# Four edits in a chained network kernel: the experts' biases, a raw-fed MLP, the quantiser's bounds, and the order of a spread

## The chip, the cores and the metric

The kernel runs on the eight cores of one Trainium2 chip. Each core takes one image of the batch (16 x 16 positions, 96 channels) through all four layers; the cores exchange nothing. The metric is the time of one execution in device microseconds, that of the slowest core. All times below are of one core, in microseconds from the start of the span.

## What is computed

Four layers on `x` of shape (8, 16, 16, 96). Cut to what the change touches:

```python
# layer 1 (second layer), after its convolution part
x  = x + (mixed @ w_out + b_out)
h2 = layernorm(x, n2_g, n2_b)
x  = x + gelu(h2 @ w1 + b1) @ w2 + b2
# layer 2: attention on layernorm(t) without gain or bias, then a binarised MLP
y  = q(h @ sign(W - mean(W)) + b)      # twice, Gelu between
#    q(y) = clip(y * 128 / (max|y| + 1e-5), -128 + 1e-5, 128 - 1e-5)
# layer 3: attention on layernorm(t), then four experts, two per token
masked = top2(softmax(x @ gate_w + gate_b)), normalised
out = sum_e masked[e] * (gelu(x @ w1[e] + b1[e]) @ w2[e] + b2[e])
```

Layer 0 (a Fourier layer with an MLP) is not changed. "Layernorm" subtracts the mean over the 96 channels and multiplies by `rstd`, the reciprocal root of variance plus epsilon.

## The kernel before

A core holds its 256 tokens as two halves of 128 partitions by 96 channels in `X`. Everything stays on the chip; `pack_*` are the inputs, loaded in ten pieces by one queue, `l3` as the last. Each engine has its own program, written out by hand, and runs it in order; semaphores tie them. What stands in an engine's program behind a waiting instruction waits with it. There is no scheduler: the order of the text is the order on the engine.

A norm (`norm`, line 927, its kinds named `L0A` to `MO`) goes: VectorE statistics (936, 939), POOL `rstd` (1318), VectorE `normed` (947), TensorE turns it (`turn`, 350), ScalarE copies half 0 and VectorE half 1 into `normed_t`. Meanwhile TensorE computes warm products on zeros (`keep_warm`, 340), as many as `NORM_WAIT` says.

The second layer's MLP is `mlp_products(1, L1B)`: six up products of the turned, normed input (390), three Gelus on ScalarE (`mlp_act`, 800), down products (398). Its input is `x_mixed` (1109). Ahead of it stands `centre_weights(1)` (383), which subtracts the channel mean from the second attention's weights by a product with `centre`; ScalarE copies the result back (`centred_weights`, 795). `centre_weights(0)` does so for the first attention.

The attentions (`attention`, `attention_dve`, `attention_act`) are fed with raw `X`: `turn_raw` (560) turns a half, ScalarE copies half 0 (869) and VectorE half 1 (1148) into `raw_t`; `spread_r` (568) spreads `rstd` over the partitions, ScalarE copies it to `r_wide` (872); `queries_keys` (575) makes the products, VectorE multiplies them by `r_wide` into `qk_t` (1152), then come the scores (597). ScalarE switches its function table to Exp ahead of that and back to Gelu behind it (`load_table`, 790: a table load and one activation on the small tile `idle`).

The quantiser (1224 to 1253): VectorE takes the largest absolute value, TensorE spreads it (681), VectorE reduces it to `gamma` (1204), makes two bounds `qtop`, `qlow` (1231, 1232), clips the first of four pieces `qy` (1235), makes `qunit` and `qscale` (1209, 1212), and clips the other three; ScalarE takes each piece through a Gelu with `qscale` as scale (913), TensorE multiplies (707). A second quantiser of the same kind follows.

The experts: `expert_up` (735), twelve Gelus (921), `expert_down` (744), VectorE adds each result times its gate to `X` (1302). The biases are added by one product: the gates are turned (751), copied by ScalarE (925), multiplied with `e_b2` (758) and added (1308).

## Time and profile before

| | |
|---|---|
| median of three runs | 98.07 us (97.90 to 98.49) |
| the profiled execution | 97.95 us |
| its span, from first to last instruction, slowest core | 96.2 us (other cores 95.3 to 96.1) |
| TensorE busy | 86.0 us, 89% |
| VectorE busy | 58.7 us, 61% |
| ScalarE busy | 42.7 us, 44% |
| POOL busy | 25.4 us, 26% |
| table loads of ScalarE | 5, 6.4 us together |
| granted TensorE clock, by core | 0.992 to 1.000 |

A busy share says little here: TensorE's 89% hold warm products too (43, 14.1 us), which are cover and not work. What counts is which engine ends last at each hand-over, and that stands in the chain of waits.

### The profile page before, as it was taken

The page shows a single profiled execution, that of the slowest core. Times are in us where ns is not written, and L with a number is a line of the kernel's source. Part 1 is how long each engine was busy: PE and PEld are TensorE (multiplying, and loading weights), DVE is VectorE, ACT ScalarE, POOL GpSimd, SP SyncE. Part 2 cuts the span into 40 slices and gives each one's busy share as a digit, 9 for nine tenths or more (in the row PEclk, how much of TensorE's full clock was granted, in tenths as well). Part 3 has the DMA queues.
Part 4 walks back from the last instruction along what each step waited for, and adds up shares of the span by engine and source line. Part 5 has one row for each costly group of instructions (what it writes and reads, how often), then busy time and mean ns, then how long its engine had stood idle before and what let it go on. Part 6 is the DMA issues. An engine that isn't in the chain of part 4 may idle for free.

```text
span 96.2 us, 1731 instructions; the slowest of 8 cores (95.3 to 96.2 us)
## 1 busy us (share of the span) xinstructions
PE 86.0 (89%) x610; PEld 60.6 (63%) x610; DVE 58.7 (61%) x202; ACT 42.7 (44%) x129; POOL 25.4 (26%) x56
## 2 busy tenths in 40 slices
PE   5969999999999998999789889799878988999990
PEld 2348465678479883975565557364546644999980
DVE  3428893585774577554998466839389837651241
ACT  4324363015620034581797830571269862556500
POOL 7412899250730134040002040002400204330000
PEclk9999999999999999999999999999999999999998
DMA  1989999984000000000000000000000000000001
GB/s 42 112 266 243 252 357 397 356 332 187 0 3 0 0 7 0 0 0 0 3 0 7 0 0 0 0 0 0 3 3 7 0 0 0 0 0 0 7 0 41
DMA packets 2052, 6.32 MB, mean 66 GB/s; under 512 B 490, under 2 KB 755, under 8 KB 1915
## 3 DMA queue, kind: packets, MB, share of 16 engines
q1 hardware_dynamic: 2025, 6.20, 21.7%
q8 instruction: 5, 0.08, 0.4%
q14 instruction: 4, 0.03, 0.1%
q10 hardware_dynamic: 18, 0.01, 0.0%
HBM read 6.10 MB, written 0.10 MB: 64 GB/s over the span
## 4 chain that ended last, share of the span: by engine, by line
PE 59%; DVE 14%; ACT 12%; DMA 5%; POOL 3%; issue 3%; SPq 0%; POOLq 0%; DVEq 0%
ACT probs L895 10%; PE psum L744 6%; DMA pack_dft_sb<-pack_dft 5%; PE psum L735 4%; PE psum L511 4%; PE psum L340 3%; PE psum L390 3%; POOL rstd L1318 3%; PE psum L630 3%; PE psum L398 3%; DVE normed L947 3%; PE psum L409 2%; PE psum L350 2%; PE psum L419 2%; PE psum L429 2%
## 5 line engine op out<-in xcount | busy, mean ns | idle before, releaser
L1318 POOL TENSOR_TENSOR rstd<-moments,exponent 128x1 f32<-128x1 f32 x18 | 9.9, 559 | 34.6 <-DVE moments L939 14.7
L340 PE MATMUL psum<-warm 128*64 128x512 bf16 x43 | 14.1, 452 | 1.0 <-POOL warm L1329 1.0
L895 ACT ACTIVATE probs<-psum,nmax 128x128 f32<-128x128 f32 (+1 forms) x24 | 9.7, 427 | 4.2 <-DVE nmax L1170 4.2
L340 PEld LDWEIGHTS psum<-warm 128*64 128x64 bf16 x43 | 4.6, 126 | 7.1 <-issue 4.1
L1170 DVE TENSOR_REDUCE nmax<-psum 128x1 f32<-128x128 f32 (+1 forms) x24 | 6.7, 349 | 1.6 <-PE psum L597 1.6
L790 ACT ACT_TABLE_LOAD x5 | 6.4, 1283 | 1.5 <-PEq L1496 1.4
L921 ACT ACTIVATE hidden<-psum,pack_l_sb 128x256 f32<-128x256 f32 x12 | 5.2, 470 | 3.5 <-PE psum L735 2.0
L621 PE MATMUL psum<-ident,probs 128*128 128x128 f32 x36 | 5.9, 288 | 0.7 <-ACT probs L895 0.5
L744 PE MATMUL psum<-pack_l_sb,hidden 128*128 128x96 f32 x48 | 6.0, 275 | 0.0
L744 PEld LDWEIGHTS psum<-pack_l_sb,hidden 128*128 128x128 f32 x48 | 5.8, 192 | 0.2
L1387 POOL COPY rec_wide<-rec 128x64 f32<-128x64 f32 (+1 forms) x6 | 1.4, 254 | 16.4 <-DVE rec L1183 16.4
L1353 POOL TENSOR_TENSOR by_im<-pack_w_sb,spectrum_im 96x576 f32<-96x576 f32 (+1 forms) x4 | 5.0, 1258 | 2.8 <-ACT spectrum_im L818 2.5
L597 PE MATMUL psum<-qk_t 32*128 32x128 f32 (+1 forms) x48 | 4.3, 365 | 1.6 <-DVE qk_t L1163 1.3
L1302 DVE SCALAR_TENSOR_TENSOR X<-psum,gates,X 128x96 f32<-128x96 f32 x8 | 2.4, 317 | 5.1 <-PE psum L744 5.0
L621 PEld LDWEIGHTS psum<-ident,probs 128*128 128x128 f32 x36 | 3.8, 141 | 2.7 <-ACT probs L895 1.9
L1177 DVE COPY probs_t<-psum 128x384 f32<-128x384 f32 x10 | 5.1, 541 | 0.6 <-PE psum L621 0.6
L895 ACT ACTIVATION_READ_ACCUMULATOR probs<-psum,nmax 128x1 f32 x24 | 5.1, 212 | 0.0
L735 PE MATMUL psum<-normed_t,pack_l_sb 96*128 96x256 f32 x18 | 4.5, 388 | 0.0
L1012 DVE TENSOR_TENSOR by_re<-pack_w_sb,psum 104x576 f32<-104x576 f32 (+1 forms) x5 | 4.2, 868 | 0.4 <-DMA pack_w_sb<-pack_w 0.4
L350 PE MATMUL psum<-ident,normed 128*96 128x128 f32 x10 | 3.1, 309 | 1.5 <-DVE normed L947 1.4
L597 PEld LDWEIGHTS psum<-qk_t 32*128 32x128 f32 x48 | 2.3, 183 | 3.0 <-DVE qk_t L1163 2.1
L511 PE MATMUL psum<-tap_w,pieces 97*128 97x192 f32 x24 | 4.2, 330 | 0.0
(207 smaller groups left out, 178.7 us busy)
## 6 DMA issues: line engine op xcount, KB each, us to landing
pack_l_sb<-pack_l SPq DMA_DIRECT2D x1, 1754.0 KB, 17.2
pack_l_sb<-pack_l SPq DMA_DIRECT2D x1, 837.5 KB, 11.1
pack_w_sb<-pack_w SPq DMA_DIRECT2D x3, 234.0 KB
pack_l_sb<-pack_l SPq DMA_DIRECT2D x1, 674.5 KB, 13.2
pack_w_sb<-pack_w SPq DMA_DIRECT2D x1, 468.0 KB
pack_l_sb<-pack_l SPq DMA_DIRECT2D x1, 385.0 KB, 9.4
pack_m_sb<-pack_m SPq DMA_DIRECT2D x1, 337.5 KB, 9.5
pack_dft_sb<-pack_dft SPq DMA_DIRECT2D x1, 295.0 KB, 4.9
```

The costliest lines, as they stand in the source:

```text
L340: mm(psum[0:WARM, bank, :], warm[:, :], warm[:, :].unsqueeze(1).broadcast_to([P, 512 // WARM, WARM]), start=True, stop=True)
L511: ins = mm(psum[:, PIECE_BANKS[k], 0:INNER], pieces[:, k, dy:dy + HH, :].rearrange("p y x -> p (y x)"), tap_w[:, k, dy, :], start=(dy == 0 ...
L597: ins = mm(psum[:, SCORE_BANKS[h], cols], qk_t[rows, u, 0, half(part_of)], qk_t[rows, u, 1, moving], start=False, stop=(part_of > 0))
L621: ins = nc.tensor.transpose(psum[:, PROBS_TURN[h], half(n)], probs[:, h, half(n)], ident)
L735: mm(psum[:, n % EUP_BANKS, 0:TOK], e_w1[:, e, half(k)], normed_t[:, :], start=True, stop=True).then_inc(eup_filled, 1)
L744: ins = mm(psum[:, edown_bank(e, t), 0:C], hidden[:, e, k, half(t)], e_w2[:, e, k, :], start=(k == 0), stop=(k == HT - 1))
L790: nc.scalar.activation(idle[:, 1:2], idle[:, 0:1], f)
L895: ins = nc.scalar.activation(probs[:, h, cols], psum[:, SCORE_BANKS[h], cols], ACT.Exp, bias=nmax[:, t, h:h + 1], accum_out=prob_sums[:, t ...
L921: nc.scalar.activation(hidden[:, e, k, :], psum[:, n % EUP_BANKS, 0:TOK], ACT.Gelu, bias=e_b1[:, e, k:k + 1]).then_inc(ehidden_ready, 1)
L1170: ins = nc.vector.tensor_reduce(nmax[:, t, h:h + 1], psum[:, SCORE_BANKS[h], cols], AX.X, ALU.max, negate=True)
L1177: nc.vector.tensor_copy(probs_t[:, h, :], psum[:, PROBS_TURN[h], 0:BLOCKS]).then_inc(probs_dve, 1)
L1318: nc.gpsimd.tensor_tensor(rstd[:, l, t:t + 1], moments[:, l, t, 1:2], exponent[:, t:t + 1], ALU.pow).then_inc(rstd_ready, 1)
```

## The change

Four edits.

1. The experts' biases: `e_b2` comes as rows spread over the partitions, and VectorE adds each expert's bias times its gate to `X`, two additions for each, placed behind the experts' own additions as `BIASES_BEHIND` says. The turned gates and the bias product go.
2. The second layer's MLP: `w1` is multiplied by the centring matrix scaled with the gain, once, early (`centred_mlp`), and the norm's bias goes into `b1_c`. The up products take the raw, turned `x_mixed`; VectorE multiplies them by the spread `rstd` into `up_scaled`, and the Gelu reads that. The centring of the second attention's weights moves from ahead of this MLP to behind the second quantiser's spread, and that of the first attention, on ScalarE, behind the column sums.
3. The quantiser's bounds and unit come from one VectorE operation with a row of three factors.
4. In the second attention the spread of `rstd` of half 1 stands between the two products of that half.

```diff
+BIASES_BEHIND = {0: (0, 1), 1: (2,), 2: (3,)}
...
-NORM_WAIT = {L0B: 3, L1A: 2, L1M: 6, L1B: 2, A2: 3, F2: 0, A3: 4, MO: 5}
+NORM_WAIT = {L0B: 3, L1A: 0, L1M: 6, A2: 3, F2: 0, A3: 4, MO: 5}
...
-           "e_b1": NE * HT, "e_b2": C, "e_w1": NE * HID, "e_w2": NE * HT * C},
+           "e_b1": NE * HT, "e_b2": NE * C, "e_w1": NE * HID, "e_w2": NE * HT * C},
...
-            def mlp_products(m, l):
-                w1, _, w2 = mlp[m]
+            def mlp_up(l):
                 def up(k, t):
-                    signalled(mm(psum[:, MLP_UP + k, half(t)], w1[:, half(k)], normed_t[:, half(t)], start=True, stop=True),
+                    signalled(mm(psum[:, MLP_UP + k, half(t)], mlp[0][0][:, half(k)], normed_t[:, half(t)], start=True,
+                                 stop=True), t, up_filled)
+                by_halves(l, UP_FIRST, up, UP_REST)
+            def centred_mlp():
+                pe.wait_ge(centre_scaled, 1)
+                mm(psum[0:C, W1_BANK, 0:HID], centre_g[:, :], mlp[1][0], start=True, stop=True).then_inc(w1_filled, 1)
+            def raw_mlp_up():
+                def turn_mixed(t):
+                    pe.wait_ge(x_mixed_ready, t + 1)
+                    nc.tensor.transpose(psum[0:C, MRAW_BANKS[t], 0:P], x_mixed[:, t, :], ident).then_inc(mraw_filled, 1)
+                def spread_r(t):
+                    pe.wait_ge(rstd_ready, HALVES * L1B + t + 1)
+                    bank, cols = MR_SPOTS[t]
+                    nc.tensor.transpose(psum[:, bank, cols], rstd[:, L1B, t:t + 1].broadcast_to([P, P]), ident
+                                        ).then_inc(mr_filled, 1)
+                def up(k, t):
+                    signalled(mm(psum[:, MLP_UP + k, half(t)], w1_c[:, half(k)], mixed_raw[:, half(t)], start=True, stop=True),
                               t, up_filled)
-                by_halves(l, UP_FIRST, up, UP_REST)
+                turn_mixed(0)
+                for k in range(HT):
+                    ins = mm(psum[:, B1_BANK, k:k + 1], mlp[1][0][:, half(k)], affine[L1B][1], start=True, stop=True)
+                ins.then_inc(b1_filled, 1)
+                turn_mixed(1)
+                pe.wait_ge(mraw_copied, 1)
+                for k in range(HT):
+                    up(k, 0)
+                pe.wait_ge(b1_ready, 1)
+                spread_r(0)
+                pe.wait_ge(mraw_copied, 2)
+                for k in range(HT - 1):
+                    up(k, 1)
+                spread_r(1)
+                up(HT - 1, 1)
+                add_residual(MLP_DOWN, UP_CONV, start=True)
+            def mlp_down(m):
+                w2 = mlp[m][2]
...
-            mlp_products(0, L0B)
+            mlp_up(L0B)
+            mlp_down(0)
+            centred_mlp()
             centre_weights(0)
             turn(L1A)
-            pe.wait_ge(w_centred, 1)
...
-            keep_warm(2, idle_bank[L1A])
+            keep_warm(2, PIECE_BANKS[1])
+            pe.wait_ge(w1_centred, 1)
...
+            pe.wait_ge(w_centred, 1)
...
-            pe.wait_ge(moments_ready, HALVES * (L1M + 1))
-            centre_weights(1)
-            turn(L1B, (MLP_DOWN, UP_CONV))
-            pe.wait_ge(w_centred, 2)
-            mlp_products(1, L1B)
+            raw_mlp_up()
+            mlp_down(1)
...
-                def queries_keys(t):
+                def queries_keys(t, between=None):
                     turned(t, l)
                     for j in range(2):
+                        if j and between:
+                            between(t)
...
-                spread_r(1)
-                queries_keys(1)
+                if a:
+                    queries_keys(1, spread_r)
+                else:
+                    spread_r(1)
+                    queries_keys(1)
...
             spread(1, QSPREAD_BANKS[1])
-            keep_warm(5, 4)
+            centre_weights(1)
+            keep_warm(3, 4)
+            pe.wait_ge(w_centred, 2)
...
-            def turn_gates():
-                pe.wait_ge(gate_step, GATE_STEPS)
-                for t in range(HALVES):
-                    ins = nc.tensor.transpose(psum[0:NE, GATE_BANK, half(t)], gates[:, t, :], ident)
-                ins.then_inc(gates_t_filled, 1)
-            def gate_bias():
-                pe.wait_ge(gates_turned, 1)
-                for t in range(HALVES):
-                    ins = mm(psum[:, GATE_BANK, C * t:C * t + C], gates_t[:, half(t)], part("l3", "e_b2", NE),
-                             start=True, stop=True)
-                ins.then_inc(gate_bias_filled, 1)
             for e in range(NE):
                 if e + 1 < NE:
                     expert_up(e + 1)
-                if e == 1:
-                    turn_gates()
                 expert_down(e)
-                if e == 2:
-                    gate_bias()
...
-                    act.wait_ge(up_filled, HT * m + k + 1)
-                    nc.scalar.activation(hidden[:, 0, k, :], psum[:, MLP_UP + k, 0:TOK], ACT.Gelu,
-                                         bias=mlp[m][1][:, k:k + 1]).then_inc(hidden_ready, 1)
+                    if m:
+                        act.wait_ge(up_scaled_ready, k + 1)
+                        nc.scalar.activation(hidden[:, 0, k, :], up_scaled[:, k, :], ACT.Gelu, bias=b1_c[:, k:k + 1]
+                                             ).then_inc(hidden_ready, 1)
+                    else:
+                        act.wait_ge(up_filled, k + 1)
+                        nc.scalar.activation(hidden[:, 0, k, :], psum[:, MLP_UP + k, 0:TOK], ACT.Gelu,
...
-            centred_weights(0)
+            nc.scalar.activation(centre_g[:, :], part("l1", "centre", C), ACT.Copy, scale=affine[L1B][0]).then_inc(centre_scaled, 1)
+            act.wait_ge(w1_filled, 1)
+            nc.scalar.activation(w1_c[:, :], psum[0:C, W1_BANK, 0:HID], ACT.Copy).then_inc(w1_centred, 1)
...
+            centred_weights(0)
...
-            centred_weights(1)
-            turned_half(L1B)
+            for t in range(HALVES):
+                act.wait_ge(mraw_filled, t + 1)
+                nc.scalar.activation(mixed_raw[:, half(t)], psum[0:C, MRAW_BANKS[t], 0:P], ACT.Copy).then_inc(mraw_copied, 1)
+            for t, (bank, cols) in enumerate(MR_SPOTS):
+                act.wait_ge(mr_filled, t + 1)
+                nc.scalar.activation(mixed_r[:, half(t)], psum[:, bank, cols], ACT.Copy).then_inc(mr_copied, 1)
             mlp_act(1)
...
                 act.wait_ge(qclipped, n + 1)
                 nc.scalar.activation(qh[:, k, cols], qy1[:, k, cols], ACT.Gelu, scale=qscale[:, 0:1]).then_inc(qh_ready, 1)
+            centred_weights(1)
             act.wait_ge(pack_loaded["l3"], 16)
...
-                if n == 2 * HT:
-                    act.wait_ge(gates_t_filled, 1)
-                    nc.scalar.activation(gates_t[:, :], psum[0:NE, GATE_BANK, 0:TOK], ACT.Copy).then_inc(gates_turned, 1)
...
-            norm(L1B, lambda t: x_mixed[:, t, :], to_normed, add_mixed, add_bias)
-            turned_half(L1B)
+            for t in range(HALVES):
+                add_mixed(t)
+                nc.vector.bn_stats(stats[:, L1B, t, 0:6], x_mixed[:, t, :]).then_inc(stats_ready, 1)
+                dve.wait_ge(stats_ready, HALVES * L1B + t + 1)
+                nc.vector.bn_aggr(moments[:, L1B, t, :], stats[:, L1B, t, :]).then_inc(moments_ready, 1)
+            add_bias(range(HALVES))
+            dve.wait_ge(b1_filled, 1)
+            nc.vector.tensor_tensor(b1_c[:, :], psum[:, B1_BANK, 0:HT], mlp[1][1], ALU.add).then_inc(b1_ready, 1)
...
+            dve.wait_ge(mr_copied, HALVES)
+            for k in range(HT):
+                dve.wait_ge(up_filled, HT + k + 1)
+                nc.vector.tensor_tensor(up_scaled[:, k, :], psum[:, MLP_UP + k, 0:TOK], mixed_r[:, :], ALU.mult
+                                        ).then_inc(up_scaled_ready, 1)
...
-            nc.vector.tensor_scalar(qtop[:, :], gamma[:, 0:1], QEPS, CLIP / QB, ALU.add, ALU.mult)
-            nc.vector.tensor_scalar(qlow[:, :], gamma[:, 0:1], QEPS, -CLIP / QB, ALU.add, ALU.mult).then_inc(qbounds, 1)
+            dve.wait_ge(qfactors_ready, 3)
+            nc.vector.scalar_tensor_tensor(qbound[:, :], gamma[:, 0:1].broadcast_to([P, 3]), QEPS, qfactors[:, :], ALU.add,
+                                           ALU.mult).then_inc(qbounds, 1)
             dve.wait_ge(qbounds, 1)
-            for n, (k, cols) in enumerate(QH_PIECES):
-                nc.vector.tensor_scalar(qy1[:, k, cols], psum[:, QUP_BANKS[k], cols], qtop[:, :], qlow[:, :], ALU.min, ALU.max
-                                        ).then_inc(qclipped, 1)
-                if n == 0:
-                    scale_unit(0)
+            nc.vector.reciprocal(qscale[:, 0:1], qbound[:, 2:3]).then_inc(qscaled, 1)
+            for k, cols in QH_PIECES:
+                nc.vector.tensor_scalar(qy1[:, k, cols], psum[:, QUP_BANKS[k], cols], qbound[:, 0:1], qbound[:, 1:2],
+                                        ALU.min, ALU.max).then_inc(qclipped, 1)
...
+            e_b2 = part("l3", "e_b2").rearrange("p (e c) -> p e c", e=NE)
...
-                        dve.wait_ge(e_added, HALVES * (e - 1) + t + 1)
+                        dve.wait_ge(e_bias_added, HALVES * BIASES_BEHIND[e - 1][-1] + t + 1)
                     nc.vector.scalar_tensor_tensor(X[:, t, :], psum[:, edown_bank(e, t), 0:C],
                                                    gates[:, t, e:e + 1], X[:, t, :], ALU.mult, ALU.add
                                                    ).then_inc(e_added, 1)
-                if e == 2:
-                    dve.wait_ge(gate_bias_filled, 1)
-                    dve.wait_ge(e_added, HALVES * (e + 1))
-                    nc.vector.tensor_tensor(X[:, :, :], psum[:, GATE_BANK, 0:HALVES * C].rearrange("p (t c) -> p t c", t=HALVES),
-                                            X[:, :, :], ALU.add).then_inc(x_updated, 1)
-                    dve.wait_ge(x_updated, HALVES * UP_A3 + 1)
+                for b in BIASES_BEHIND.get(e, ()):
+                    for t in range(HALVES):
+                        dve.wait_ge(e_added, HALVES * e + t + 1)
+                        if b != BIASES_BEHIND[e][0]:
+                            dve.wait_ge(e_bias_added, HALVES * (b - 1) + t + 1)
+                        nc.vector.scalar_tensor_tensor(X[:, t, :], e_b2[:, b, :], gates[:, t, b:b + 1], X[:, t, :],
+                                                       ALU.mult, ALU.add).then_inc(e_bias_added, 1)
...
+            for n, factor in enumerate((CLIP / QB, -CLIP / QB, 1.0 / QB)):
+                nc.gpsimd.memset(qfactors[:, n:n + 1], factor).then_inc(qfactors_ready, 1)
```

The instructions as they stand on the engines, from just behind the products with `scaled_out` in the second layer to the first masks of the attention, on TensorE (`w_c` is `w1_c`). Before:

```order
L383 MATMUL psum<-pack_l_sb 96x480
L340 MATMUL psum<-warm 64x512 x2
L350 MATMUL psum<-ident,normed 96x128
L377 MATMUL psum<-X,ident 128x96 x2
L350 MATMUL psum<-ident,normed 96x128
L390 MATMUL psum<-normed_t,pack_l_sb 128x128 x6
L398 MATMUL psum<-pack_l_sb,hidden 128x96 x6
L549 MATMUL psum<-mask_b,ident_b 128x384 x2
```

and now:

```order
L412 MATMUL psum<-ident,x_mixed 96x128
L426 MATMUL psum<-pack_l_sb 128x1 x3
L412 MATMUL psum<-ident,x_mixed 96x128
L421 MATMUL psum<-mixed_raw,w_c 128x128 x3
L417 MATMUL psum<-ident,rstd 128x128
L421 MATMUL psum<-mixed_raw,w_c 128x128 x2
L417 MATMUL psum<-ident,rstd 128x128
L421 MATMUL psum<-mixed_raw,w_c 128x128
L386 MATMUL psum<-X,ident 128x96 x2
L447 MATMUL psum<-pack_l_sb,hidden 128x96 x6
L596 MATMUL psum<-mask_b,ident_b 128x384 x2
```

One product with `pack_l_sb` of 480 columns (`centre_weights(1)`) and the warm products are gone; turns, small bias products and spreads lie among the up products. On ScalarE, from the quantiser's Gelus to the second attention, before:

```order
L913 ACTIVATE qh<-qy,qscale 128x128 x2
L913 ACTIVATE qh<-qy,qscale 128x256 x2
L790 ACT_TABLE_LOAD
L790 ACTIVATE idle<-idle 128x1
L869 ACTIVATE raw_t<-psum 96x128
L872 ACTIVATE r_wide<-psum 128x128 x2
```

and now:

```order
L960 ACTIVATE qh<-qy,qscale 128x128 x2
L960 ACTIVATE qh<-qy,qscale 128x256 x2
L830 ACTIVATE pack_l_sb<-psum 96x480
L825 ACT_TABLE_LOAD
L825 ACTIVATE idle<-idle 128x1
L916 ACTIVATE raw_t<-psum 96x128
L919 ACTIVATE r_wide<-psum 128x128 x2
```

The copy of the centred weights (96x480) now stands ahead of the table load. On TensorE, at the same place, before:

```order
L340 MATMUL psum<-warm 64x512 x2
L681 MATMUL psum<-ident,qmax 128x128
L340 MATMUL psum<-warm 64x512 x5
L549 MATMUL psum<-mask_b,ident_b 128x384 x2
L560 MATMUL psum<-ident,X 96x128
L549 MATMUL psum<-mask_b,ident_b 128x384 x2
```

and now:

```order
L349 MATMUL psum<-warm 64x512 x2
L733 MATMUL psum<-ident,qmax 128x128
L392 MATMUL psum<-pack_l_sb 96x480
L349 MATMUL psum<-warm 64x512 x3
L596 MATMUL psum<-mask_b,ident_b 128x384 x2
L607 MATMUL psum<-ident,X 96x128
L596 MATMUL psum<-mask_b,ident_b 128x384 x2
```

The product of 480 columns stands between the second spread (`qmax`) and three warm products, where five stood. In the experts, on TensorE, the two turns of `gates` and the two products with `gates_t` are gone, and on VectorE this stands at the program's end:

```order
L1359 SCALAR_TENSOR_TENSOR X<-psum,gates,X 128x96 x2
L1367 SCALAR_TENSOR_TENSOR X<-pack_l_sb,gates,X 128x96 x4
L1359 SCALAR_TENSOR_TENSOR X<-psum,gates,X 128x96 x2
L1367 SCALAR_TENSOR_TENSOR X<-pack_l_sb,gates,X 128x96 x2
L1359 SCALAR_TENSOR_TENSOR X<-psum,gates,X 128x96 x2
L1367 SCALAR_TENSOR_TENSOR X<-pack_l_sb,gates,X 128x96 x2
L1359 SCALAR_TENSOR_TENSOR X<-psum,gates,X 128x96 x2
```

where each line that reads `pack_l_sb` is a bias addition.

## Rows read from the trace of the kernel before

**Rows 1.** The page, its fourth part: shares of the chain by engine.

```profile
PE 59%; DVE 14%; ACT 12%; DMA 5%; POOL 3%; issue 3%; SPq 0%; POOLq 0%; DVEq 0%
```

**Rows 2.** Chain of waits, experts: start us, us, engine and line, count.

```profile
87.63 0.22 PE psum L751 x2
...
91.80 0.61 PE psum L758 x4
92.41 1.52 PE psum L744 x12
...
93.96 0.32 DVE X L1302
```

**Rows 3.** Timeline, quantiser: start us, us, engine line operation, idle before.

```profile
60.18 0.15 DVE L1231 TENSOR_SCALAR qtop<-gamma 128x1 f32<-128x1 f32 x1
...
60.76 0.14 DVE L1209 TENSOR_SCALAR qunit<-gamma 128x1 f32<-128x1 f32 x1
60.94 0.16 DVE L1212 RECIPROCAL qscale<-qunit 128x1 f32<-128x1 f32 x1
61.02 0.39 DVE L1235 TENSOR_SCALAR qy<-psum,qtop,qlow 128x128 f32<-128x128 f32 x1
...
61.33 0.99 DVE L1235 TENSOR_SCALAR qy<-psum,qtop,qlow 128x256 f32<-128x256 f32 x2
...
61.90 0.51 ACT L913 ACTIVATE qh<-qy,qscale 128x256 f32<-128x256 f32 x1
```

**Rows 4.** Timeline, second layer's MLP, all engines.

```profile
36.26 0.29 DVE L1109 SCALAR_TENSOR_TENSOR x_mixed<-psum,rstd,shift 128x96 f32<-128x96 f32 x1
...
37.00 0.39 DVE L1116 TENSOR_TENSOR X<-x_mixed,pack_l_sb 128x96 f32<-128x96 f32 x2
37.16 0.63 POOL L1318 TENSOR_TENSOR rstd<-moments,exponent 128x1 f32<-128x1 f32 x1 [0.19 <-DVE moments L939]
...
38.63 1.58 PE L390 MATMUL psum<-normed_t,pack_l_sb 96*128 96x128 f32 x12
...
39.58 1.20 ACT L800 ACTIVATE hidden<-psum,pack_l_sb 128x256 f32<-128x256 f32 x3 [1.09 <-PE psum L390]
```

**Rows 5.** Timeline, start of the second attention, all engines.

```profile
66.80 0.28 PE L560 MATMUL psum<-ident,X 128*96 128x128 f32 x1
...
67.37 0.28 PE L568 MATMUL psum<-ident,rstd 128*128 128x128 f32 x1
67.68 0.28 ACT L872 ACTIVATE r_wide<-psum 128x128 f32<-128x128 f32 x1 [1.02 <-PE psum L568]
...
67.91 0.32 PE L568 MATMUL psum<-ident,rstd 128*128 128x128 f32 x1 [0.26 <-POOL rstd L1318]
...
68.78 0.42 DVE L1152 TENSOR_TENSOR qk_t<-psum,r_wide 128x256 f32<-128x256 f32 x1 [0.37 <-PE psum L575]
```

**Rows 6.** Timeline, second quantiser to the attention, ScalarE and TensorE's warm products.

```profile
62.88 1.28 ACT L790 ACT_TABLE_LOAD   x1
...
64.17 0.20 ACT L790 ACTIVATE idle<-idle 128x1 f32<-128x1 f32 x1
64.33 1.27 PE L340 MATMUL psum<-warm 128*64 128x512 bf16 x5
...
66.38 0.27 ACT L869 ACTIVATE raw_t<-psum 96x128 f32<-96x128 f32 x1 [2.01 <-PE psum L560]
```

**Rows 7.** Timeline, experts, VectorE: second addition of the third expert.

```profile
91.84 0.32 DVE L1302 SCALAR_TENSOR_TENSOR X<-psum,gates,X 128x96 f32<-128x96 f32 x1 [0.35 <-PE psum L744]
```

**Rows 8.** Timeline, `centre_weights(1)` and the copy of its result.

```profile
35.74 0.97 PE L383 MATMUL psum<-pack_l_sb 96*96 96x480 f32 x2
...
36.75 0.57 ACT L795 ACTIVATE pack_l_sb<-psum 96x480 f32<-96x480 f32 x1 [1.80 <-PE psum L383]
```

**Rows 9.** TensorE at the start (timeline), and by stretch: us, busy (count) per engine, PEclk.

```profile
0.99 4.47 PE L340 MATMUL psum<-warm 128*64 128x512 bf16 x10 [0.99 <-POOL warm L1329]
...
64.00:70.00 6.00, 5.45 (x40) 2.88 (x39) 3.55 (x14) 1.19 (x5) 1.65 (x3) 1.00 0.01 1
```

More of the change, by code:

```diff
@@ L204, in build_program @@
         cmp_a, cmp_b = sb("cmp_a", [P, HALVES, NE * NE]), sb("cmp_b", [P, HALVES, NE * NE])
-        gates, gates_t = sb("gates", [P, HALVES, NE]), sb("gates_t", [NE, TOK])
+        gates = sb("gates", [P, HALVES, NE])
         warm = sb("warm", [P, WARM], BF16)
@@ L243, in build_program @@
         out_scaled, sums_filled, sums_copied = sem("out_scaled"), sem("sums_filled"), sem("sums_copied")
+        centre_scaled, w1_filled, w1_centred, b1_filled, b1_ready = (
+            sem(n) for n in ("centre_scaled", "w1_filled", "w1_centred", "b1_filled", "b1_ready"))
+        mraw_filled, mraw_copied, mr_filled, mr_copied = sem("mraw_filled"), sem("mraw_copied"), sem("mr_filled"), sem("mr_copied")
+        up_scaled_ready = sem("up_scaled_ready")
         x_biased_ready, shift_ready, x_mixed_ready = sem("x_biased_ready"), sem("shift_ready"), sem("x_mixed_ready")
@@ L284, in build_program @@
         EUP_BANKS, GATE_BANK = 3, 7
+        W1_BANK, B1_BANK = 5, 4
+        MRAW_BANKS, MR_SPOTS = (2, 3), ((4, half(0)), (2, half(2)))
         edown_bank = lambda e, t: EUP_BANKS + HALVES * (e % 2) + t
         w_out = part("l1", "w_out", C).rearrange("p (k c) -> p k c", k=2)
-        turn_banks = {L0B: MLP_TURN, L1A: (2, 3), L1B: MLP_TURN, A2: (2, 3), F2: (2, 3), A3: (2, 3), MO: (2, 3)}
+        turn_banks = {L0B: MLP_TURN, L1A: (2, 3), A2: (2, 3), F2: (2, 3), A3: (2, 3), MO: (2, 3)}
         QUP_BANKS, QDOWN_BANK, QSPREAD_BANKS = (6, 7, 0), 1, (5, 3)
@@ L798, in mlp_act @@
                 for k in range(HT):
-                    act.wait_ge(up_filled, HT * m + k + 1)
-                    nc.scalar.activation(hidden[:, 0, k, :], psum[:, MLP_UP + k, 0:TOK], ACT.Gelu,
-                                         bias=mlp[m][1][:, k:k + 1]).then_inc(hidden_ready, 1)
+                    if m:
[5 more added lines that the diff above has]
+                        nc.scalar.activation(hidden[:, 0, k, :], psum[:, MLP_UP + k, 0:TOK], ACT.Gelu,
+                                             bias=mlp[m][1][:, k:k + 1]).then_inc(hidden_ready, 1)
             act.dma_start(pack["taps"][:, :], pack_d["taps"]).then_inc(pack_loaded["taps"], 16)
@@ L1483 @@
                     "b_proj": rows(a["L3_attn_b_proj"]), "gate_w": a["L3_ffn_gate_w"], "gate_b": rows(a["L3_ffn_gate_b"]),
-                    "e_b1": a["L3_ffn_b1"].reshape(NE, HT, P).transpose(2, 0, 1).reshape(P, -1), "e_b2": a["L3_ffn_b2"],
+                    "e_b1": a["L3_ffn_b1"].reshape(NE, HT, P).transpose(2, 0, 1).reshape(P, -1), "e_b2": rows(a["L3_ffn_b2"]),
                     "e_w1": a["L3_ffn_w1"].transpose(1, 0, 2).reshape(C, -1),
```

18 lines of the change are left out of this document (10 added, 8 removed).

## The prediction

> **What bounds the kernel now.** I read the chain of waits first, because the kernel is one long dependence chain on one core: TensorE holds 59% of it, VectorE 14%, ScalarE 12%, and the four engines hand over every few tenths of a microsecond [rows 1]. So each edit is priced where it touches that chain. I then read the chain in four stretches and the timeline beside it, to see what the engine that isn't on the chain is doing. In the experts (83 to 94 us) the chain is TensorE alone, product after product without a gap: the gates' turn takes 0.22 us of it, the bias product 0.61 us, and then the last expert's down products and one VectorE addition end the program [rows 2]. In the quantiser it is VectorE: bounds, one clipped piece, the scale, two more pieces, and only then ScalarE's third piece [rows 3]. In the second layer's MLP it goes from `x_mixed` over `rstd` and the normalised, turned input to six up products and three Gelus [rows 4]. Ahead of the last attention it goes through POOL's `rstd` and two copies of ScalarE [rows 5]. The reader should see in [rows 6] that ScalarE is idle there: its switch from Gelu to Exp starts at 62.88, right behind the last Gelu of the quantiser, and the first thing it owes anybody is the copy at 66.38, 2.01 us after the switch is over.
>
> **Experts' bias.** TensorE loses two turns (0.22) and two bias products (0.61) [rows 2]. TensorE has no gap on either side, so both come off the chain: -0.83 us. ScalarE loses a copy of the turned gates. VectorE loses one addition and gains eight of `X`, each about 0.32 us, the price of its `X` update [rows 2, 7]. Six of the eight lie behind the first two experts, where VectorE waits for TensorE. The last two lie between the third and the fourth expert: the second addition of the third expert ends at 91.84 + 0.32 = 92.16 before the change [rows 7], at 91.94 without the turns; two bias additions bring VectorE to 92.6. The last expert's products run from 92.41 to 93.93 before, from 91.58 to 93.10 now [rows 2]; their first half is filled in the middle, at about 92.35. The first half's addition is delayed by 0.25 and over at 92.9, the second's, which ends the program, by nothing. If that cover were gone, it would cost 0.32 us per addition. The `l3` pack grows by 288 columns of 128 rows, 147 KB; it is the last load in its queue, and with the change nothing reads it before the second attention's weights, behind the quantiser, so I price it at nothing.
>
> **Quantiser's bounds.** Before: bounds issued from 60.18, then the first piece, unit 60.76, reciprocal 60.94, second piece 61.02, third 61.33 [rows 3]. Now one operation at 60.18 gives both bounds and the unit, the reciprocal follows it after the 0.18 us which a dependent operation stands behind a small one (60.76 to 60.94), so at 60.36; the first piece 0.08 behind it (60.94 to 61.02), at 60.44; the second 0.31 later (61.02 to 61.33), at 60.75; the third at 61.06. The third piece is what ScalarE starts on at 61.90 and TensorE waits for. It comes 0.27 earlier: -0.27 us.
>
> **The second attention's centred weights, moved.** `centre_weights(1)` and its copy leave the wait ahead of the MLP and now stand behind the second `spread`. TensorE's side is covered: the product takes 0.97 us [rows 8] and takes the place of two of five warm products (1.27 us for five, [rows 6]), while VectorE still computes the scale; three warm products at 0.25 bring it to 66.05. ScalarE's side is not. In order on its queue now stand: last Gelu of the quantiser, the copy of the weights, the table switch, the `idle` activation, the copy of `raw_t`. The switch can't start before the copy, and the copy waits for the product. In the old run's times: product 64.33 to 65.30, copy 0.57 [rows 8] to 65.91, switch 1.28 to 67.21, idle activation 0.20 [rows 6] to 67.42. So `raw_t` of half 0 is copied at 67.42 where it was at 66.38: 1.04 us late. Queued behind it are TensorE's turn of half 1 (66.80 becomes 67.83), then `r_wide` of half 0: its spread stands 0.57 behind that turn, its copy 0.31 behind the spread, so 68.71 for 67.68. Of half 1, before, the chain came over POOL's second `rstd` to a spread at 67.91 and two products; now `rstd` is long there, and what is late is TensorE: spread of half 0 at 68.40, first product 68.60, spread of half 1 at 68.84, second product, and the copy of `r_wide` 69.17 to 69.45. `qk_t` of half 1 starts at 69.48 where it was 68.78 [rows 5]: +0.70 us. The slack of about 0.35 that POOL gave absorbs the rest. The new order of spread and product would bring some 0.2 us where `rstd` of half 1 comes last; with ScalarE late it brings nothing. Bounds: +0.35 if TensorE catches up better than by these rows, +1.04 if all of the delay goes through.
>
> The rows show a load of 1.28 us and an `idle` activation that starts 0.01 us behind it [rows 6]: nothing is seen between them. The Trainium skill (ScalarE: Activation LUTs, What ACT_TABLE_LOAD costs) puts a switch at about 2.66 us, the load and a drain of 1.38 us together. By that total the copy would come 1.38 us later still, and the sum would be about +1.0 us instead of -0.40.
>
> **Second layer's MLP.** What goes: one product with `centre`, two warm products, the normalisation, the turned input. What comes: three small products for the bias, two turns of `x_mixed`, two spreads of `rstd`, four ScalarE copies, and three VectorE passes of 128x256 between the up products and the Gelus. The gain is that the up products don't wait for `rstd`; the loss is that `rstd` still has to arrive ahead of the first Gelu, over three hops. Forward from [rows 4]: `x_mixed` of half 1 ends at 36.55; turned and copied (0.28 each [rows 5]) by 37.2. TensorE from about 36.65: the turn, three products of half 0 at 0.26 (1.58 for six), to 37.65; the bias is ready at 37.5, behind VectorE's `X` additions that end at 37.39; spread of half 0, two products, to 38.35; spread of half 1 (its `rstd` is there at 37.79) is filled at 38.64, copied at 38.96. VectorE's three passes, 0.45 apart (0.99 for two of that shape, [rows 3]), start at 39.00, 39.45, 39.90, the last ends at 40.32, and the last Gelu at about 40.83. Before it ended at 40.78 (39.58 + 1.20). So 0.0 us. Bounds: if the spread went at once when `rstd` is there, -0.5; if the three small products take 0.26 each and hold up the turn of half 1, +0.3. The four sign operations of VectorE (1.1 us) fit between 37.45 and 39.0; without that cover they would be on the chain.
>
> **First layer's side.** The product of `w1` (four fifths of the 0.97) comes ahead of `centre_weights(0)` and takes the place of two warm products; the turn of half 1, which the chain uses, needs its input only then. The `idle` cover moves, the chain doesn't: 0.0, at most +0.1.
>
> **Sum.** -0.83 - 0.27 + 0.70 + 0.0 + 0.0 = -0.40 us. The profiled execution took 97.95 us (its span is 96.2), 0.12 under the median of the runs, 98.07; so 97.55 against 97.95, or 97.67 against the median.
>
> **Rivals.** *The switch stays hidden* (0.13): the load is done ahead of the copy, or the copy comes early. For it: 2.01 us of idle ScalarE before. Against it: the switch stands behind the copy in ScalarE's order. It gives -1.10: 96.97. *The raw MLP pays* (0.20): TensorE is through the half-0 products before `rstd` of half 1 arrives, and the last Gelu ends 0.4 earlier. For it: `rstd` comes 0.5 us before I let its spread go. It gives -0.80: 97.27. *The raw MLP costs* (0.12): the small products and the waits on VectorE's queue put the first pass 0.35 later. It gives -0.05: 98.02. *TensorE's clock falls* (0.08), the one that ends slower: warm products go from five to three and TensorE now has nothing from about 66.9 to 67.8, where it was busy 5.45 of 6.00 us [rows 9]. Ten warm products at the program's start, after idleness, took 4.47 us, 0.43 apart, which is the 1.2 GHz level; five in this stretch 1.27 us, 0.22 apart, the 2.4 GHz level [rows 6, 9]. At the lower level each microsecond of TensorE on the chain costs 0.9 more; it decides from about 0.45 us of such work, and for 1.2 us of products between `raw_t` and the scores it gives +1.1, so +0.7 in all: 98.8. Against it: the granted clock was 1.00 over that stretch, and TensorE waited as often ahead of the first attention. *The switch costs more than its row* (0.03): a part of it is hidden in the 2.01 us of idle time. If that part is as long as the load's own row, 1.28 us, it gives +0.88: 98.95; it decides from 0.40 us. Against it: the `idle` activation runs right behind the load. This is the case that the skill's page above speaks for.
>
> **Chances.** The forecast holds with 0.44, its own range 97.3 to 98.0. With the rivals the range that leaves out 2 in 10 is 96.9 to 98.4: the hidden switch at the lower end, the costly MLP and a part of the price of a lower clock at the upper. About 1% is what a measurement can tell here, so faster means under 97.1: most of the hidden switch, a part of the raw MLP that pays in full, 0.20. Slower means over 99.05: part of the clock's case and of the costlier switch, and the full delay with a costly MLP, 0.07. Between: 0.73.
>
> **What would show it.** The switch at about 65.7 and `raw_t` of half 0 right behind it, about 1.0 us later against its turn than before; `qk_t` of half 1 after `r_wide`, not after `rstd`. The third quantiser piece 0.9 behind the bounds instead of 1.15. The experts' products from the first to the last without the 0.83. The last Gelu of the second MLP at 40.8. I am wrong if the switch starts ahead of the weights' copy, or if that Gelu moves by more than 0.3.

## The result, and the profile after

The changed kernel takes 97.02 us (median of four runs, 96.80 to 97.18) where the kernel before takes 98.17 us on the same chip. The ratio is 0.9885, its 95% interval 0.9853 to 0.9918: 1.15 us faster by the medians. The forecast was 0.40 us faster (97.7), the range 96.9 to 98.4. The time lies just inside the range, at its lower end, in the band of over 1% that had a chance of 0.20, and outside the likeliest case's own range of 97.3 to 98.0.

Cores start their inverse Fourier products, which stand behind the first loads, at different times (16.3 to 17.2 us before, 16.0 to 17.5 after), and from there on do the same work in the same time to 0.04 us. So I compare stages, not positions. Each mark is the start of an instruction in the timeline; the values are the middle of the eight cores, which agree to 0.04 us. A minus means that the kernel after is faster.

| stage, from start to start | before | after | forecast of the change | measured |
|---|---|---|---|---|
| inverse Fourier products to `x_mixed` of half 0 | 18.35 | 18.35 | 0.0 | 0.0 |
| to the table load behind the second MLP's Gelus | 5.30 | 5.02 | 0.0 | -0.28 |
| to the first `gamma` | 19.05 | 19.05 | 0.0 | 0.0 |
| to the second `gamma` | 4.58 | 4.34 | -0.27 | -0.24 |
| to the table load behind the last attention | 13.74 | 14.20 | +0.70 | +0.46 |
| to the experts' first Gelu | 4.73 | 4.73 | 0.0 | 0.0 |
| to VectorE's last addition | 11.05 | 10.05 | -0.83 | -1.00 |
| sum | | | -0.40 | -1.06 |

The stages give 1.06 us where the medians give 1.15; the difference is well inside the interval of the ratio, which reaches from 0.8 to 1.4 us.

The chain of waits of the kernel after, experts (columns as in [rows 2]):

```profile
85.23 1.31 PE psum L797 x12
86.55 1.32 PE psum L788 x6
87.87 1.31 PE psum L797 x12
89.18 1.32 PE psum L788 x6
90.51 2.67 PE psum L797 x24
93.17 0.03 issue
93.20 0.32 DVE X L1359
```

TensorE has nothing between its products now. VectorE's part of it, from the timeline: bias additions come in pairs of 0.54 us, 0.22 apart, and the last pair ends at 92.63, ahead of the last half's product; answers to [rows 7].

```profile
91.86 0.32 DVE L1359 SCALAR_TENSOR_TENSOR X<-psum,gates,X 128x96 f32<-128x96 f32 x1 [0.35 <-PE psum L797]
92.09 0.54 DVE L1367 SCALAR_TENSOR_TENSOR X<-pack_l_sb,gates,X 128x96 f32<-128x96 f32 x2
92.55 0.31 DVE L1359 SCALAR_TENSOR_TENSOR X<-psum,gates,X 128x96 f32<-128x96 f32 x1
...
93.20 0.32 DVE L1359 SCALAR_TENSOR_TENSOR X<-psum,gates,X 128x96 f32<-128x96 f32 x1 [0.34 <-PE psum L797]
```

The quantiser's timeline, beside [rows 3]: bounds at 60.20, reciprocal 60.40, first piece 60.48, the Gelus of ScalarE end 0.24 us earlier against `gamma`.

```profile
60.20 0.16 DVE L1288 SCALAR_TENSOR_TENSOR qbound<-gamma,qfactors 128x3 f32<-128x3 f32 x1
60.40 0.16 DVE L1291 RECIPROCAL qscale<-qbound 128x1 f32<-128x1 f32 x1
60.48 1.62 DVE L1293 TENSOR_SCALAR qy<-psum,qbound 128x128 f32<-128x128 f32 x4
60.97 1.67 ACT L960 ACTIVATE qh<-qy,qscale 128x128 f32<-128x128 f32 x4 [3.90 <-DVE qy L1293]
```

The second layer's MLP, timeline, beside [rows 4]. The reader should see that the `rstd` of half 1 is there at 38.11, its spread starts at 38.43 (behind TensorE's products), and the three passes of VectorE take 1.09 us together:

```profile
36.93 0.31 PE L412 MATMUL psum<-ident,x_mixed 128*96 128x128 f32 x1
...
37.48 0.63 POOL L1376 TENSOR_TENSOR rstd<-moments,exponent 128x1 f32<-128x1 f32 x1 [0.19 <-DVE moments L1171]
...
38.43 0.27 PE L417 MATMUL psum<-ident,rstd 128*128 128x128 f32 x1
...
38.74 0.28 ACT L910 ACTIVATE mixed_r<-psum 128x128 f32<-128x128 f32 x1 [0.28 <-PE psum L417]
...
39.05 1.09 DVE L1188 TENSOR_TENSOR up_scaled<-psum,mixed_r 128x256 f32<-128x256 f32 x3 [0.32 <-ACT mixed_r L910]
39.51 1.31 ACT L836 ACTIVATE hidden<-up_scaled,b_c 128x256 f32<-128x256 f32 x3 [0.49 <-DVE up_scaled L1188]
```

The start of the second attention, timeline, beside [rows 5, 6]. ScalarE's idle time has moved ahead of the weights' copy, and now TensorE waits for ScalarE's `raw_t` (0.79 us) where ScalarE had waited for TensorE (2.01 us). The last line holds both halves of `qk_t`: half 0 starts at 68.60 and half 1 at 69.02, right behind it, without idle time between them.

```profile
64.02 0.97 PE L392 MATMUL psum<-pack_l_sb 96*96 96x480 f32 x2
...
65.02 0.57 ACT L830 ACTIVATE pack_l_sb<-psum 96x480 f32<-96x480 f32 x1 [2.38 <-PE psum L392]
...
65.61 1.28 ACT L825 ACT_TABLE_LOAD   x1
...
66.90 0.20 ACT L825 ACTIVATE idle<-idle 128x1 f32<-128x1 f32 x1
67.01 0.25 ACT L916 ACTIVATE raw_t<-psum 96x128 f32<-96x128 f32 x1
...
67.41 0.29 PE L607 MATMUL psum<-ident,X 128*96 128x128 f32 x1 [0.79 <-ACT raw_t L916]
...
68.29 0.70 ACT L919 ACTIVATE r_wide<-psum 128x128 f32<-128x128 f32 x2 [1.03 <-PE psum L615]
...
68.60 0.85 DVE L1208 TENSOR_TENSOR qk_t<-psum,r_wide 128x256 f32<-128x256 f32 x2 [0.58 <-ACT r_wide L919]
```

### The profile page after: what moved, and what is told of

Same layout as the page of the kernel before. It is cut to its first block, busy times and chain, and to the rows that moved or that the text cites. A ratio compares the mean times of both kernels' runs of the same rounds, so it can differ in the third digit from the quotient of the medians.

```text
span 95.5 us, 1743 instructions; the slowest of 8 cores (94.0 to 95.5 us)
## 1 busy us (share of the span) xinstructions
PE 83.7 (88%) x608; PEld 59.7 (62%) x608; DVE 60.6 (63%) x208; ACT 43.6 (46%) x133; POOL 25.6 (27%) x59
## 4 chain that ended last, share of the span: by engine, by line
PE 55%; ACT 16%; DVE 11%; DMA 9%; issue 3%; POOL 2%; SPq 2%; DVEq 0%; POOLq 0%; ACTq 0%
ACT probs L942 10%; DMA pack_w_sb<-pack_w 9%; PE psum L797 6%; PE psum L788 4%; PE psum L560 4%; PE psum L447 3%; PE psum L682 3%; DVE normed L992 2%; POOL rstd L1376 2%; PE psum L646 2%; PE psum L478 2%; PE psum L349 2%; PE psum L576 2%; PE psum L398 2%; PE psum L537 2%
## 5 line engine op out<-in xcount | busy, mean ns | idle before, releaser
L349 PE MATMUL psum<-warm 128*64 128x512 bf16 x37 | 11.9, 446 | 1.0 <-POOL warm L1387 1.0
L349 PEld LDWEIGHTS psum<-warm 128*64 128x64 bf16 x37 | 4.0, 125 | 5.8 <-issue 2.9
L560 PEld LDWEIGHTS psum<-tap_w,pieces 97*128 97x128 f32 x24 | 3.9, 190 | 0.4 <-issue 0.4
```

What stands on the lines that cost most here:

```text
L349: mm(psum[0:WARM, bank, :], warm[:, :], warm[:, :].unsqueeze(1).broadcast_to([P, 512 // WARM, WARM]), start=True, stop=True)
L560: ins = mm(psum[:, PIECE_BANKS[k], 0:INNER], pieces[:, k, dy:dy + HH, :].rearrange("p y x -> p (y x)"), tap_w[:, k, dy, :], start=(dy == 0 ...
```

## The experiments

The theory after the profile: four independent terms that add up, and a late table switch that eats most of what two edits bring. The rival: the terms hang together, so that an edit alone brings something else.

**Experts' bias alone**, in the kernel before:

```diff
-                if e == 1:
-                    turn_gates()
-                if e == 2:
-                    gate_bias()
+                for b in BIASES_BEHIND.get(e, ()):
+                    ...
+                        nc.vector.scalar_tensor_tensor(X[:, t, :], e_b2[:, b, :], gates[:, t, b:b + 1], X[:, t, :], ...
```

> The kernel before with the first edit alone (experts' biases on VectorE). The forecast's term: TensorE loses 0.22 us of turns and 0.61 us of bias products. The profile of the whole change has the experts' stage 1.0 us shorter (first up product of the experts to VectorE's last addition), so there is 0.17 us more than the term. Theory A (the removal is all there is, and the bias product cost more than its own 0.61 because the products behind it started late): -0.9 to -1.05 us against before, ratio about 0.990, nothing else moved. Rival B (TensorE's saving is given back in VectorE's queue or by the longer load of the last pack): -0.5 us or less. Rival C (the single edit carries the whole measured gain of 1.15 us and the others cancel): -1.15 us.

Measured: 97.07 us against 98.11, ratio 0.9884 (0.9854 to 0.9914), 1.04 us faster. The experts' stage is 10.05 us, all others as before. So this edit alone is as fast as the whole change: the other three together bring 0.06 us by the stages.

**The bias product dropped**, turns and copy of the gates kept. The VectorE addition of its result goes as well, so this kernel's output lacks the biases of the experts' second layer:

```diff
-                if e == 2:
-                    gate_bias()
```

> The kernel before without the product of the turned gates with the experts' biases and without the addition of its result, so the biases of the second layer of the experts are left out of the output; the gates are still turned and copied. Theory A (the bias product cost TensorE more than the 0.61 us under its own name, since the products behind it took 1.52 us where such a set takes 1.31): the stage from the first Gelu of the experts to VectorE's last addition falls from 11.05 us to about 10.28 us, 0.77 us less, and what is left to the 10.05 of the first edit alone is the turns' 0.22. Rival B (the extra 0.17 us belongs to the turns, or to VectorE's addition behind the third expert): the stage falls by 0.61 us only, to 10.44.

Measured: 97.47 us against 98.00, ratio 0.9929 (0.9904 to 0.9953); the stage is 10.27 us. The product and the addition of its result cost 0.78 us of the stage, the turns 0.22. In the chain the last two sets of down products take 2.67 us here too, where they took 1.31 and 1.52 with the bias product of 0.61 between them [rows 2]:

```profile
87.84 0.22 PE psum L751 x2
88.06 1.31 PE psum L744 x12
89.38 1.32 PE psum L735 x6
90.70 2.67 PE psum L744 x24
```

The trace of the kernel before shows where the 0.78 us lie. Inside the down products and inside the bias product, one start on TensorE follows another by 0.11 us. At the step into the bias product the first two starts come 0.20 and 0.19 us behind the one ahead, and at the step out of it again 0.20 and 0.19. That is 0.33 us more than the four starts of the product would take at 0.11 each (0.45 us). So half of the extra stands in the product's own 0.61 us and half in the 1.52 us of the set behind it. In the kernel without the product all starts there are 0.11 apart.

**The bounds alone**, in the kernel before (the third edit's hunk as in the diff above):

> The kernel before with the third edit alone (the quantiser's bounds and unit in one operation). Theory A: the stage from one gamma to the next falls from 4.58 us to 4.34 us, -0.24 us, as in the profile of the whole change, and the total by the same (ratio about 0.9975). Rival B: ScalarE is the bound of the pieces and the total stays as it was, within 0.05 us.

Measured: 97.85 us against 98.11, ratio 0.9979 (0.9953 to 1.0004). The interval includes no change; the stage doesn't: 4.34 us for 4.58 on all eight cores, the other stages as before. The stage shows the 0.24, the total alone doesn't.

**The move alone**, in the kernel before:

```diff
-            pe.wait_ge(moments_ready, HALVES * (L1M + 1))
-            centre_weights(1)
             turn(L1B, (MLP_DOWN, UP_CONV))
-            pe.wait_ge(w_centred, 2)
...
-            keep_warm(5, 4)
+            centre_weights(1)
+            keep_warm(3, 4)
+            pe.wait_ge(w_centred, 2)
```

> The kernel before with one thing changed: the centring of the second attention's weights stands behind the second quantiser's spread (in bank 0, with three warm products for five), the MLP stays normed. Theory A (the copy of the weights holds the table switch back): ScalarE's table load starts about 1.1 us behind the second gamma where it started 1.6 us ahead of it, raw_t of half 0 comes about 0.9 to 1.05 us later, and the whole is slower by 0.45 to 0.7 us (ratio about 1.005 to 1.007), with nothing won ahead of the MLP. Rival B (the switch is hidden): within 0.1 us of before. Rival C (the product of 480 columns and the warm products in front of the second MLP were on its path): the stage from x_mixed to the last Gelu falls below 5.30 us and the total is faster.

Measured: 100.82 us against 98.11, ratio 1.0232 (1.0182 to 1.0282). That is none of the three. The switch costs what theory A says: 14.20 us for 13.74 in that stage, on all cores. But in the profiled execution two cores have a second loss, and it was not this execution alone: in six of the seven at least one core had a mean granted clock of 0.964 or 0.965, in the seventh one had 0.976. Some cores of the profiled execution:

```profile
core 4: 95.5 us, clock 0.992
core 5: 97.7 us, clock 0.983
core 6: 95.8 us, clock 1.000
core 7: 99.1 us, clock 0.965
```

Core 7 by stretches (columns as in [rows 9], PEclk is the seventh number of a line):

```profile
34.00:36.00 2.00, 2.00 (x16) 1.77 (x15) 1.72 (x8) 0.44 (x2) 0.43 (x1) 1.00 0.00 0
36.00:38.00 2.00, 0.78 (x4) 0.34 (x3) 1.69 (x9) 0.00 (x0) 1.18 (x2) 0.87 0.00 0
38.00:40.00 2.00, 2.00 (x12) 2.00 (x12) 0.98 (x4) 0.46 (x1) 0.00 (x0) 0.50 0.00 0
40.00:42.00 2.00, 2.00 (x11) 2.00 (x11) 0.53 (x4) 1.17 (x3) 0.00 (x0) 0.50 0.00 0
42.00:44.00 2.00, 2.00 (x12) 1.99 (x12) 0.58 (x3) 1.69 (x3) 0.04 (x1) 0.50 0.00 0
```

and its TensorE there:

```profile
37.66 0.45 PE L350 MATMUL psum<-ident,normed 128*96 128x128 f32 x1 [1.22 <-DVE normed L945]
...
38.91 2.78 PE L390 MATMUL psum<-normed_t,pack_l_sb 96*128 96x128 f32 x12
```

TensorE was idle for 1.22 us in front of the turn, and then ran with a granted clock of 0.50, the 1.2 GHz level: twelve records of the up products in 2.78 us for 1.58 [rows 4]. The stage from `x_mixed` to the table load is 6.74 us on core 7 and 6.52 on core 5, against 5.27 on the other six, which have the same idle time and no fall. The clock of core 7 was back at its full level at about 44.3 us, that of core 5 already at about 40.9.

**The move with its cover**: the same, with six warm products ahead of the MLP's turn.

```diff
-NORM_WAIT = {L0B: 3, L1A: 2, L1M: 6, L1B: 2, A2: 3, F2: 0, A3: 4, MO: 5}
+NORM_WAIT = {L0B: 3, L1A: 2, L1M: 6, L1B: 6, A2: 3, F2: 0, A3: 4, MO: 5}
```

> The kernel with the move alone, with six warm products ahead of the second MLP's turn instead of two. With the move alone two cores of the profile had a granted clock of 0.50 from about 38 to 45 us, behind 1.22 us of idle TensorE, and took 97.7 and 99.1 us; the other six took 95.4 to 96.4. Theory A (the product of 480 columns was also TensorE's cover, and its loss let the clock fall): with four more warm products, 0.9 us, all cores stay at a granted clock near 1.00, the stage from x_mixed to the last Gelu is 5.3 us on each of them, and the whole is slower than before by only the late switch, 0.46 us: about 98.5 us, ratio 1.005. Rival B (the clock falls for another reason, or some neighbour's): cores at 96.5 to 99 us with clocks of 0.96 to 0.98 stay in most executions, and the median stays above 100 us.

Measured: 98.62 us against 98.08, ratio 1.0043 (1.0020 to 1.0067), spans 96.1 to 96.5, clocks 0.994 to 1.000; stages 5.27 and 14.19. Theory A: four warm products bring the ratio from 1.0232 to 1.0043, and the late switch is left, 0.46 us. The wait ahead of the turn is 0.36 us here and 0.41 in the kernel before, where the product of 480 columns fills the time, against 1.22 with the move alone. On core 7, this kernel first, then the kernel before:

```profile
37.53 0.32 PE L350 MATMUL psum<-ident,normed 128*96 128x128 f32 x1 [0.36 <-DVE normed L945]
37.50 0.32 PE L350 MATMUL psum<-ident,normed 128*96 128x128 f32 x1 [0.41 <-DVE normed L947]
```

In one of twelve executions a core was still at 0.965, and the kernel before had two such in the 35 executions measured beside these two runs: the cover makes the fall rare, not impossible. Another of the twelve took 99.94 us on a core with a clock of 1.000; what held that one up, no trace shows.

**The MLP undone in the kernel after**, with the same cover (`NORM_WAIT[L1B]` 6):

> The kernel after with its MLP as before (normed input, no product of w1 with the centring matrix), with six warm products ahead of its turn; biases, bounds, the moved centring and the order of the spread as in the kernel after. Theory A (the raw feed is worth the 0.28 us that the stage from x_mixed to the last Gelu shows, 5.30 to 5.02): that stage is 5.27 to 5.30 us, all other stages are as in the kernel after, and the whole takes 0.25 to 0.3 us more than the kernel after, about 97.3 us, ratio 0.992. Rival B (the raw feed is worth nothing by itself and the 0.28 us came from the product of 480 columns that left): the stage is 5.0 to 5.1 us here too, and the whole as the kernel after.

Measured: 97.27 us against 98.08, ratio 0.9908 (0.9880 to 0.9936); the stage is 5.27 us, all others as in the kernel after. Theory A: against 5.02 the raw feed is worth 0.25 us. The other 0.03 of the 0.28 came with the move, which has 5.27 for 5.30 on its undisturbed cores.

So the terms add up by the stages: -1.00 for the biases, -0.24 for the bounds, +0.46 and -0.03 for the move, -0.25 for the raw feed, -1.06 together. Where they hang together is the clock: the move without its cover or the raw feed is the exception.

**The switch first**, in the kernel after:

```diff
             def attention_act(a, l):
-                load_table(ACT.Exp)
+                if not a:
+                    load_table(ACT.Exp)
...
+            load_table(ACT.Exp)
             centred_weights(1)
```

> The kernel after with ScalarE's switch to the Exp table ahead of the copy of the second attention's centred weights, nothing else moved. Theory A (the late switch is what the move costs, and the spread between the two products can only then pay): the table load starts right behind the quantiser's last Gelu, raw_t of half 0 follows TensorE's turn, qk_t of half 1 starts 4.1 to 4.2 us behind the second gamma (4.34 before, 4.80 after), and the whole is 0.45 to 0.67 us faster than the kernel after: 96.4 to 96.6 us against 97.02, ratio to before about 0.983. Rival B (the copy itself, not the switch, is late, or TensorE's wait for it is): less than 0.15 us faster than the kernel after.

Measured: 96.45 us against 98.11, ratio 0.9821 (0.9793 to 0.9849). The stage from the second `gamma` is 13.60 us: 0.60 less than in the kernel after, 0.14 less than before. ScalarE of core 0 (timeline): the load is over before the weights' copy can start.

```profile
62.69 1.28 ACT L825 ACT_TABLE_LOAD   x1
63.99 0.20 ACT L825 ACTIVATE idle<-idle 128x1 f32<-128x1 f32 x1
65.06 0.57 ACT L830 ACTIVATE pack_l_sb<-psum 96x480 f32<-96x480 f32 x1 [0.87 <-PE psum L392]
66.42 0.27 ACT L917 ACTIVATE raw_t<-psum 96x128 f32<-96x128 f32 x1 [0.80 <-PE psum L607]
```

**The switch first, with the old order of the spread**:

```diff
-                if a:
-                    queries_keys(1, spread_r)
-                else:
-                    spread_r(1)
-                    queries_keys(1)
+                spread_r(1)
+                queries_keys(1)
```

> The kernel with the switch first, with the spread of rstd of half 1 ahead of both products again, as before the change. Theory A (the new order pays where rstd of half 1 comes last, which it does once the switch is out of the way): the stage from the second gamma to the load behind the attention goes from 13.60 us to 13.74 us or a little more, and the whole is 0.14 us slower than with the new order. Rival B (the order makes no difference): 13.60 us, as with the new order.

Measured: 96.65 us against 98.08, ratio 0.9844 (0.9818 to 0.9870); the stage is 13.74 us. The new order is worth 0.14 us once the switch is out of the way. With the late switch it brings nothing, as the prediction said: the kernels of the move, without and with its cover, have the old order and take 14.20 and 14.19 us in this stage; the kernel after has the new order and takes 14.20. In the kernel with the move alone `r_wide` of half 1 is ready 0.24 us ahead of its use, and `qk_t` of half 1 starts when VectorE is through with half 0, with no idle time between them.

**The switch first and an earlier spread in the MLP**:

```diff
-                for k in range(HT - 1):
-                    up(k, 1)
+                up(0, 1)
                 spread_r(1)
-                up(HT - 1, 1)
+                for k in range(1, HT):
+                    up(k, 1)
```

> The kernel with the switch first, and in the raw-fed MLP the spread of rstd of half 1 behind the first up product of that half instead of the second. Theory A (the spread waits for TensorE, not for rstd, so TensorE's order is the MLP's bound): in the kernel after rstd of half 1 is there at 38.11 us and its spread starts at 38.43; one product earlier the spread comes 0.24 us earlier, and the stage from x_mixed to the last Gelu goes from 5.02 to 4.8 us, the whole to about 96.25 us. Rival B (the up product of half 1 that is now behind the spread, or ScalarE's copies, bounds the first VectorE pass): 5.02 us or more.

Measured: 96.04 us against 98.08, ratio 0.9794 (0.9764 to 0.9824), the fastest kernel of the study: 2.0 us under the kernel before. The stage is 4.79 us for 5.02. Against the kernel after, the stages give 0.83 us: 0.60 from the switch and 0.23 from the earlier spread. On core 0, whose `x_mixed` of half 0 starts at 35.38, the spread of half 1 comes 2.39 us behind it, where the kernel after has 2.61 (35.82 to 38.43):

```profile
37.77 0.28 PE L417 MATMUL psum<-ident,rstd 128*128 128x128 f32 x1
...
38.39 1.09 DVE L1190 TENSOR_TENSOR up_scaled<-psum,mixed_r 128x256 f32<-128x256 f32 x3
```

## Why the prediction was right, and where not

The direction and the range held; the likeliest case did not. It was 0.66 us short of the stages' sum, and nearly all of that lies in three terms, all of which erred the same way. That the time still fell inside the range, 0.1 us from its lower end, is in part luck: the range was laid out for other rivals, the hidden switch above all, and the switch was not hidden.

- *"TensorE has no gap on either side, so both come off the chain: -0.83 us."* Mis-sized: -1.00. The turns cost 0.22 as put. The bias product cost 0.78 and not the 0.61 under its own name in the chain: the set of down products behind it took 1.52 us where it takes 1.36 behind another set (2.67 - 1.31), and without the product that surplus is gone. I took the group's own piece and overlooked the longer piece behind it, which stood in the same rows. The cover on VectorE was right, to the 92.6 at which the bias additions end. The longer load was free, as priced.
- *"-0.27" for the quantiser.* -0.24. The reciprocal stands 0.20 behind the bounds, not 0.18, and the third piece 0.32 behind the second, not 0.31.
- *"+0.70" for the moved weights.* The mechanism was right, hop by hop, up to the last one: product, copy, load, `idle`, `raw_t`, turn of half 1, `r_wide` of half 0. The size was +0.46. Against the second `gamma` the product started 0.1 us sooner than the warm product's row let me think, and ScalarE's copy of `raw_t` overlapped the `idle` activation by 0.1; I had put the pieces end to end. Some 0.05 more went in the hops behind. The last hop was another: I had `qk_t` of half 1 wait for its copy of `r_wide`, but VectorE's `qk_t` of half 0 ended last there (68.60 and 0.42 us, with half 1 at 69.02). The slack was about as put: `raw_t` of half 0 came 0.84 late and `qk_t` of half 1 0.46, so 0.38 was absorbed where I had 0.35.
- *"So 0.0 us" for the MLP.* The step that failed by most: -0.28, of which 0.25 is the raw feed. I let TensorE take 1.70 us from the turn of half 1 to the spread of half 1; it took 1.50 (36.93 to 38.43), since the up products start 0.22 apart and the 0.26 that I used is their busy time shared out, with the last one's end in it. And I took VectorE's passes 0.45 apart from the quantiser's clipping; of this kind they come 0.33 apart (1.09 for three that last 0.42). Part of this was given back: the last Gelu ended 0.68 us behind the last pass for my 0.51, since the three Gelus, 0.4 apart, are now what ends last. It was the rival that had 0.20, "the raw MLP pays", at 0.28 of its 0.40. Its reason held as well: TensorE was through the products of half 0 before `rstd` of half 1 came, which in turn was there 0.3 us before its spread went. Letting it go one product earlier brought another 0.23. The sign that I had named for being wrong, a Gelu that moves by more than 0.3, was just not reached.
- *The switch stays hidden*, 0.13: it was not, as the move with its cover shows without anything else changed. *The switch costs more than its row*, 0.03: it didn't. The load took 1.28 us and the `idle` activation ran 0.01 behind it (65.61, 66.90), now with no idle time in which a further part could hide. The Trainium skill (ScalarE: Activation LUTs, What ACT_TABLE_LOAD costs) adds a drain of 1.38 us; here `raw_t` of half 0 was copied 1.40 us behind the start of the load, which leaves no room for it, so the measurement decides against that total.
- *TensorE's clock falls*, 0.08: not in the changed kernel, whose granted clock is 0.997 to 1.000 by core. I had it behind the quantiser, where the warm products went from five to three and TensorE then waited 0.79 us for `raw_t`; nothing fell there. The danger was in the other place that lost a product, ahead of the second MLP, and I had listed that product as going without a price and without naming what it covered. The raw feed fills that stretch with TensorE's own work, and none of the four executions of the kernel after shows a fall; the move without it does. Two edits that I priced one by one depend on each other there.

## What to carry to other kernels

When an instruction is moved on an in-order engine, look at what now stands behind it: here a copy of 0.57 us took a table load of 1.28 us with it into the path, and putting the load ahead of the copy brought 0.6 us. The price of a removed instruction on a busy engine without gaps is read from start to start across its neighbours, not from its own piece. And a product off the path may be TensorE's cover: before it goes, ask what TensorE does in its place.

## What the runs showed of the hardware

That the clock falls on some cores only was not expected. With TensorE idle for 1.22 us ahead of a turn, core 7 ran from 37.5 to 44.3 us at a granted clock of 0.50 and lost 1.5 us in that stage and 1.0 in the next. Core 5 ran at 0.50 from 37.5 to 40.9 and lost 1.3. Six cores with the same program and the same pause lost nothing, and with a pause of 0.36 us none of the eight fell. What decides between cores is open.

The other: a pair of products with only four rows of weights, between products with 128, took 0.78 us off the chain when it went. Four starts at the usual 0.11 would be 0.45; the other 0.33 stands at the two steps, from 128 rows to four and back, with starts 0.20 and 0.19 apart. Whether the number of rows does it is open: no run has a product there with more rows.
